# Routing the last two batches earlier, with fewer operations, in a cross-attention and mixture-of-experts kernel

**Profile.** One profiled execution on the slowest core, in us unless ns is written; L12 is line 12 of the kernel. 1 busy time (PEld: TensorE's weight loads), 2 busy tenths in 40 slices (PEclk: granted clock), 3 DMA queues, 4 the chain that ended last, 5 costly groups with the idle time before them and its releaser, 6 DMA issues.

```text
span 547.9 us, 10456 instructions
## 1 busy us (share of the span) xinstructions
PE 483.2 (88%) x3400; PEld 441.9 (81%) x3400; DVE 389.9 (71%) x893; ACT 307.2 (56%) x561; POOL 316.6 (58%) x317
## 2 busy tenths in 40 slices
PE   6999997979999999999999886797875999999942
PEld 5577776879999999999999886696865999998831
DVE  3655557658679798898978788588661667654786
ACT  4456566365655748484755829275542787774310
POOL 5578776363736776676774658124777666674000
PEclk9799998989999999999999889698896999999976
DMA  7237029999999941101024253465446666634952
GB/s 221 78 107 246 32 81 305 328 341 339 306 325 335 338 178 45 43 28 61 2 87 172 88 188 120 115 188 177 155 152 186 186 190 204 191 129 159 406 194 77
DMA packets 33913, 97.32 MB, mean 178 GB/s; under 512 B 5213, under 2 KB 22469, under 8 KB 33093
## 3 DMA queue, kind: packets, MB, share of 16 engines
q1 hardware_dynamic: 26389, 76.43, 43.3%
q0 software_dynamic: 6912, 19.93, 9.7%
q10 hardware_dynamic: 560, 0.30, 0.5%
HBM read 74.33 MB, written 60.06 MB: 245 GB/s over the span
## 4 chain that ended last, share of the span: by engine, by line
PE 56%; DVE 14%; ACT 8%; issue 6%; POOL 6%; DMA 6%; SPq 2%; DVEq 0%; POOLq 0%; ACTq 0%
PE bank L499 38%; PE bank L713 6%; PE bank L536 4%; POOL slots L1915 4%; DVE acc L1684 3%; DMA zg<-slots 3%; PE bank L556 3%; PE bank L763 2%; POOL choices L1932 2%; DMA slots<-zrow,slot_row 2%; DVE qnT_lo L374 1%; ACT hf L1022 1%; ACT qnT_hi L989 1%; DMA kv_z<-in_ctx 1%; SPq L435 1%
## 5 line engine op out<-in xcount | busy, mean ns | idle before, releaser
L1932 POOL DMA_INDIRECT choices<-ybuf,dest_tile x80 | 77.3, 966 | 43.9 <-ACT ybuf L1150 27.7
L1915 POOL DMA_INDIRECT slots<-zrow,slot_row x64 | 72.1, 1126 | 31.1 <-issue 19.0
L1821 POOL TENSOR_TENSOR rs_n<-rs_n,half 128x16 f32<-128x16 f32 (+1 forms) x24 | 70.3, 2931 | 2.0
L499 PE MATMUL bank<-ew,zTr_hi 128*128 x320 | 63.0, 295 | 0.4 <-DVE hp L1660 0.4
L499 PEld LDWEIGHTS bank<-ew,zTr_hi 128*128 128x128 f32 x320 | 52.5, 201 | 0.8 <-issue 0.7
L499 PE MATMUL bank<-ew,zTr_lo 128*128 x160 | 46.8, 293 | 0.0
L499 PE MATMUL bank<-xnT_hi,w_hi 128*128 128x256 f32 x128 | 38.9, 304 | 3.6 <-DVE xnT_lo L374 3.2
L713 PE MATMUL bank<-w_hi,h_hi 128*128 128x256 f32 x128 | 38.5, 301 | 2.9 <-DVE h_lo L374 1.6
L763 PE MATMUL bank<-ident,zg 128*128 128x128 f32 x160 | 27.2, 298 | 14.2 <-DMA zg<-slots 14.0
L374 DVE TENSOR_TENSOR zTr_lo<-bank,zTr_hi 128x512 fp32r<-128x512 f32 x40 | 27.5, 688 | 15.3 <-ACT zTr_hi L1130 13.4
L499 PE MATMUL bank<-W_hi,qnT_hi 128*128 128x256 f32 x128 | 37.2, 291 | 1.1 <-DVE qnT_lo L374 1.1
(11 more groups left out here) (241 smaller groups left out, 1629.9 us busy)
## 6 DMA issues: line engine op xcount, KB each, us to landing
slots<-pad_block SPq DMA_DIRECT2D x16, 2304.0 KB, 23.2
zg<-slots SPq DMA_DIRECT2D x80, 144.0 KB, 2.2
fin<-choices SPq DMA_DIRECT2D x16, 512.0 KB, 10.9
ew_raw<-in_experts SPq DMA_DIRECT2D x16, 384.0 KB, 4.1
qn<-in_L_xattn_w SPq DMA_DIRECT2D x4, 512.0 KB, 4.7
acc<-in_x SPq DMA_DIRECT2D x4, 512.0 KB, 5.7
out<-acc SPq DMA_DIRECT2D x4, 512.0 KB, 3.3
choices<-ybuf,dest_tile POOLq DMA_INDIRECT x80, 2.4
```

Source lines behind the costliest of these rows:

```text
L499: last = pe.matmul(out_, a, b, start=(n == 0 and m == 0), stop=(n == len(chunks) - 1 and m == 2))
L1821: return pool.tensor_tensor(dst, dst, half[0:dst.shape[0], 0:n], ALU.pow)
L1915: pool.indirect_dma_start(slots, bass.IndirectOffsetOnAxis(slot_row[:, a % 2, TOPK * t + j:TOPK * t + j + 1], 0), zrow[:, a % 2, t, :], No ...
L1932: pool.indirect_dma_start(choices, bass.IndirectOffsetOnAxis(dest_tile[:, k % 8, t:t + 1], 0), ybuf[k % 8][:, t, :], None).then_inc(y_out[ ...
```

**Old kernel.**

| | before |
|---|---|
| time, median of 3 runs | 548.07 us (547.31 to 549.53) |
| the profiled execution | 549.6 us, span 547.9 us |
| PE busy | 483.2 us (88%) |
| DVE busy | 389.9 us (71%) |
| POOL busy | 316.6 us (58%) |
| ACT busy | 307.2 us (56%) |
| PE busy from 375 to 390 us, 390 to 405 us, 405 to 420 us | 12.42, 12.11, 4.97 us of 15 |
| PE busy from 460 to 480 us | 19.81 us of 20 |
| PE and DVE busy from 530 to 540 us | 4.34 and 9.72 us of 10 |

**Reference program.**

```python
x = x + xattn(_layernorm(x), ctx)            # x is 8 x 256 x 256; attention over 77 rows, then an MLP of 1024
z = _layernorm(x)                            # 2048 tokens of 256
scores = sigmoid(z @ router_weight.T)        # 16 experts in 4 groups
sc = scores + e_bias
group_scores = sum(top_k(sc.reshape(T, 4, 4), 2)[0], axis=-1)
gidx = top_k(group_scores, 2)[1]             # two groups stay
tidx = top_k(where(mask_of(gidx), sc, 0.0), 4)[1]
tw = take_along_axis(scores, tidx); tw = 2.5 * tw / (sum(tw) + 1e-20)
routed = sum over the 4 chosen experts of tw * down(silu(gate(z)) * up(z))   # inner size 128
shared = mlp(z)                              # two shared experts of inner size 128
x = x + routed + shared
```

**Patch.** Batch 6 is routed (`group_scores` to `slot_rows`) and scattered ahead of the first pair. The last z norm is moved to stand behind the first two pairs' z halves; batch 7 is routed in pairs 2 to 5, and the second plan is made in pairs 6 to 9 instead of 9 to 12. GpSimd scatters all of batch 6 before the first products, and all of batch 7 after five pairs' products. The group scores take three operations instead of five, the slot rows two instead of three (the regions' offsets now come through the matmul of the positions), the count of tiles three instead of five. The experts' splits and some operations of batches 5 to 7 change places. At the end, the first shared gate and up products are issued between the last pairs' stages, the shared product alternates between two pairs of banks, and for blocks 0 to 2 TensorE adds the fourth plane of `choices` in PSUM by a matmul with the identity, so that VectorE adds three planes there and four in the last block, ahead of the shared product.

```diff
+        chosen = sb("chosen", [P, (TT + 1) * NB + 1, E], BF16)
+        minus_region = sb("minus_region", [P, E], BF16)
...
-                    terms = [(tri, selb[:, TT * a + t, :])]
+                    terms = [(tri, chosen_by(a)[:, t, :]), (ones, chosen_before(a))]
                     if t:
-                        terms.append((ones, selb[:, TT * a, :]))
-                    if a:
-                        terms.append((ones, sel_sum[:, a, :]))
+                        terms.append((ones, chosen_by(a)[:, 0, :]))
                     for n, (u, v) in enumerate(terms):
                         last = pe.matmul(out_, u[:], v, start=n == 0, stop=n == len(terms) - 1)
                 if a == FIRST_NB - 1 or a == NB - 1:
                     pe.wait_ge(sum_made, 1 + a // (NB - 1))
-                    last = pe.matmul(cnt_at(a // (NB - 1)), ones[:], sel_sum[:, a + 1, :], start=True, stop=True)
+                    pe.matmul(cnt_at(a // (NB - 1)), ones[:], minus_region[:], start=True, stop=False)
+                    last = pe.matmul(cnt_at(a // (NB - 1)), ones[:], chosen_before(a + 1), start=False, stop=True)
...
             def down(tb):
                 pe.wait_ge(hT_split, SH * (tb + 1))
                 if tb == 0:
                     pe.wait_ge(y_copied, PAIRS)
-                else:
-                    pe.wait_ge(y_added, tb)
-                for t in range(TPB):
-                    last = product(bk2(4)[:, t * D:(t + 1) * D],
-                                   lambda n: [w[:, (SH * tb + n) % 4, t * P:(t + 1) * P] for w in hT],
-                                   lambda n: [esh[:, n, s, 2 * D:3 * D] for s in range(2)], range(SH))
+                elif tb > 1:
+                    pe.wait_ge(y_added, tb - 1)
+                for m in range(2):
+                    for t in range(2 * m, 2 * m + 2):
+                        for n in range(SH):
+                            for i, (a, w) in enumerate(passes([u[:, (SH * tb + n) % 4, t * P:(t + 1) * P] for u in hT],
+                                                              [esh[:, n, s, 2 * D:3 * D] for s in range(2)])):
+                                last = pe.matmul(y_bank(tb)[:, t * D:(t + 1) * D], a, w, start=t == 2 * m and n == 0 and i == 0,
+                                                 stop=tb == TB - 1 and t == 2 * m + 1 and n == SH - 1 and i == 2)
                 last.then_inc(dn_raw, 1)
+
+            def add_plane(tb):
+                pe.wait_ge(fin_in[tb], 16 * TOPK)
+                for m in range(2):
+                    last = pe.matmul(y_bank(tb)[:, m * BLK:(m + 1) * BLK], ident[:], fin[tb][3][:, m * BLK:(m + 1) * BLK],
+                                     start=False, stop=True)
+                last.then_inc(plane_added, 1)
...
             logits(5)
             mlp_up(6, 3)
             attend(7)
+            positions(5)
             mlp_down(6, 0)
-            positions(5)
             middle_transposes(7)
             mlp_down(6, 1)
             mlp_up(7, 0)
...
             last_transposes(6)
             mlp_up(7, 3)
             plan_rows(0)
+            logits(6)
             mlp_down(7, 0)
-            logits(6)
             mlp_down(7, 1)
+            positions(6)
             tile_transposes(0)
             tile_transposes(1)
             for k in range(PAIRS + 2):
                 if k < PAIRS:
                     tile_gate_up(k)
+                if k == PAIRS:
+                    up(0, 0)
                 if 0 <= k - 1 < PAIRS:
                     tile_hidden(k - 1)
                 if k + 2 < PAIRS:
                     tile_transposes(k + 2)
+                if k == PAIRS + 1:
+                    up(0, 1)
                 if 0 <= k - 2 < PAIRS:
                     tile_down(k - 2)
+                if k == 0:
+                    last_transposes(7)
                 if k == 1:
-                    last_transposes(7)
-                if k == 3:
-                    positions(6)
                     logits(7)
-                if k == 7:
+                if k == 4:
                     positions(7)
-                if k == 11:
+                if k == 8:
                     plan_rows(1)
-            for o in range(SH):
-                up(o, 0)
-                up(o, 1)
+            up(1, 0)
+            up(1, 1)
             for tb in range(TB):
                 if tb + 1 < TB:
                     for o in range(SH * (tb + 1), SH * (tb + 2)):
                         up(o, 0)
                         up(o, 1)
+                if tb:
+                    add_plane(tb - 1)
                 down(tb)
...
+                if k == 0:
+                    z_copy(7)
                 if k == 1:
-                    z_copy(7)
+                    scores(7)
                 if k == 2:
                     expert_hi(14)
-                if k == 4:
-                    scores(7)
+                if k == 5:
...
-                link(dve.tensor_tensor(biased[:], score[:], ebias.unsqueeze(1).broadcast_to([P, TT, E]), ALU.add))
-                v = biased[:].rearrange("p t (q c) -> p (t q) c", c=2)
-                dve.tensor_tensor(cand[:, :, :, 1:3].rearrange("p t g a -> p (t g) a"), v[:, :, 0].rearrange("p (q a) -> p q a", a=2),
-                                  v[:, :, 1].rearrange("p (q a) -> p q a", a=2), ALU.add)
-                link(dve.tensor_tensor(larger.rearrange("p t g a -> p (t g a)"), v[:, :, 0], v[:, :, 1], ALU.max))
-                link(dve.tensor_tensor(cand[:, :, :, 0], larger[:, :, :, 0], larger[:, :, :, 1], ALU.add))
-                link(dve.tensor_reduce(gs, cand, AX.X, ALU.max))
+                link(dve.tensor_tensor(biased[:], score[:].rearrange("p t (g i) -> p (t g) i", g=GROUPS).unsqueeze(2).broadcast_to([P, TT * GROUPS, 2, EG]),
+                                       ebias.rearrange("p (q i) -> p q i", i=EG).unsqueeze(2).broadcast_to([P, TT * GROUPS, 2, EG]), ALU.add))
+                link(dve.tensor_tensor(pair_sums, biased[:, :, 0, :].unsqueeze(2).broadcast_to([P, TT * GROUPS, 2, EG]), next_bias, ALU.add))
+                link(dve.tensor_reduce(gs.rearrange("p t g -> p (t g)"), pair_sums, AX.XY, ALU.max))
...
             def slot_rows(a):
                 dve.wait_ge(pos_raw, a + 1)
                 dve.wait_ge(c_made, a + 1)
-                if a == FIRST_NB:
-                    dve.wait_ge(score_made, NB)
                 if a > 1:
                     dve.wait_ge(scattered[a % 2], 16 * TT * TOPK * (a // 2))
-                link(dve.tensor_tensor(masked[:], pos_at(a).rearrange("p (t e) -> p t e", t=TT),
-                                       region_e.unsqueeze(1).broadcast_to([P, TT, E]), ALU.add))
-                link(dve.tensor_tensor(hit[:], onehot[:], masked[:].unsqueeze(2).broadcast_to([P, TT, TOPK, E]), ALU.mult))
...
             def plan_counts(i):
                 dve.wait_ge(pos_raw, (FIRST_NB, NB)[i])
                 dve.wait_ge(qnT_raw, 4 * NB)
-                link(dve.tensor_scalar(in_e[:], cnt_at(i), float((1 - P, 0)[i]), None, ALU.add))
-                steps = hit[:].rearrange("p t k e -> p (t k e)").rearrange("p (a b) -> p a b", a=E // 2)
-                for half_ in range(2):
-                    link(dve.tensor_tensor(steps, in_e[:, half_ * 8:half_ * 8 + 8].unsqueeze(2).broadcast_to([P, 8, E]),
-                                           r128.unsqueeze(1).broadcast_to([P, 8, E]), ALU.is_gt))
-                    link(dve.tensor_reduce(T_e[:, half_ * 8:half_ * 8 + 8], steps, AX.X, ALU.add))
+                link(dve.tensor_scalar(in_e[:], cnt_at(i), (0.25 - P / 2, P / 2 - 0.75)[i], 1.0 / P, ALU.add, ALU.mult))
+                link(dve.tensor_scalar(in_e[:], in_e[:], float(3 << 22), None, ALU.add))
+                link(dve.tensor_scalar(T_e[:], in_e[:], float(3 << 22), None, ALU.subtract))
...
             def add_shared(tb):
-                dve.wait_ge(dn_raw, tb + 1)
+                dve.wait_ge(dn_raw if tb == TB - 1 else plane_added, tb + 1)
                 a = acc[:, BB * tb:BB * (tb + 1), :].rearrange("p b n -> p (b n)")
-                dve.tensor_tensor(a, bk2(4), a, ALU.add).then_inc(y_added, 1)
+                dve.tensor_tensor(a, bk2(4 + 2 * (tb % 2)), a, ALU.add).then_inc(y_added, 1)
 
             def add_choices(tb):
                 a = acc[:, BB * tb:BB * (tb + 1), :].rearrange("p b n -> p (b n)")
                 dve.wait_ge(fin_in[tb], 16 * TOPK)
-                if tb < 3:
-                    dve.wait_ge(y_added, tb + 1)
-                for j in range(TOPK):
-                    last = dve.tensor_tensor(a, fin[tb][j][:], a, ALU.add)
-                    if j < 3 or tb == 3:
-                        link(last)
-                return last
+                for j in range(TOPK if tb == TB - 1 else TOPK - 1):
+                    link(dve.tensor_tensor(a, fin[tb][j][:], a, ALU.add))
...
+            h_low(6, 3)
+            combine_weights(5)
             attended(7)
             attended_variance(7)
-            h_low(6, 3)
-            combine_weights(5)
```

(145 more changed lines are left out.)

33 lines of the change are left out of this document (11 added, 22 removed).

**Estimate beforehand.** It took TensorE as the limit up to 345 us and VectorE from 516 us. Gains of 13 us in the pairs, 5 us at the end and 0.5 us make 18.5 us; less a GpSimd margin, 530 us, between 523 and 539 us.

**After the run.** The edit saved 3.6% of the run time.

The kernel took 547.72 us before the change and 528.49 us after it (medians of four runs each): 19.2 us less. The ratio, which is estimated from all runs and not from the two medians, is 0.9635, with a 95% interval of 0.9605 to 0.9666. The profiled executions have spans of 547.9 and 527.5 us.

The account below looks back on a forecast made before the run.

Parts of the forecast that it names:

- The wait for tile 32's load goes: In the first sixteen pairs: the one 10.0 us wait for tile 32's load, behind batch 7's scatter, was expected to go.
- Of the other 12 us I count 5 us gained: In the first sixteen pairs: of 12 us lost to VectorE's routing and planning chains, half of which stays, 5 us gained.
- Pair 0 starts some 2 us later: Ahead of the pairs: batch 6's routing fits mostly into VectorE's 4.59 us idle; four expert splits move behind it, delaying pair 0.
- That makes 5 us: At the end: three of sixteen plane adds move to TensorE, 3.7 us, and earlier adds close gaps of about 1.5 us.
- Another 0.5 us: At the front of the end: feeding the first shared products into the drain of the pairs gains about 0.5 us.
- The margin for GpSimd: An unsized deduction from the 18.5 us gain, because GpSimd's 96 indirect DMAs fill most of the pairs' time.

**Why the prediction was right in its sum and wrong in its parts.**

The experts work on tiles of 128 rows, two to a pair, in 40 pairs; a pair takes 2.80 us when nothing holds it up. GpSimd issues the indirect DMAs that scatter a batch's rows into the experts' table, and later each pair's products out of it. At the end VectorE adds the sixteen planes of these products, and the shared experts' product, to the residual.

The main cause of the gain is where the routing and scattering of batches 6 and 7 stand. With only those places put back, the kernel took 545.56 us instead of 528.49 us; the ratios to the kernel before, 0.9925 against 0.9635, make 16 us of it. The prediction named 530 us, from 13 us gained in the pairs and 5.5 us at the end. The traces have 19.9 us in the pairs and 0.3 us at the end; kernels with one of the two put back, by their times, have 16 us for the places and 3.5 us for the end. By both, the first term was too small and the second too large. It is the traces that show this; the intervals of the times, 12 to 20 us and 1 to 6 us, would hold the predicted terms too. That the sum of 18.5 us came so near the measured 19.2 us is luck.

- **The wait for tile 32's load goes: right.** Tile 32, the first of pair 16, is the first that needs the rows of batches 6 and 7. TensorE stood 10.0 us for it before; after the change no wait for a tile's load is over 2.0 us, and among the first sixteen pairs none is over 0.5 us. GpSimd issues batch 7's last scatter at 388.5 us instead of 410.4 us. With batch 7's scatter put back behind seven and eight pairs' products, and nothing else, the wait was 4.6 us and the kernel took 533.58 us.
- **"Of the other 12 us I count 5 us gained": this is the step that was mis-sized.** The prediction counted 22 us lost in the first sixteen pairs, took 10 us of it as the wait for the load, and the rest as VectorE's chains of routing and planning, of which half would stay. The loss itself was counted short: the products at 418.45 us, which it took for pair 16's, end in the silu at 422.32 us, which is pair 15's. So its 67.1 us held fifteen steps and not sixteen. From pair 0's silu on ScalarE to pair 16's the traces have 71.4 us before and 51.5 us after; at 2.80 us a pair that is 26.6 us lost before and 6.7 us after. So the change recovers 19.9 us there, not 10 and 5; besides the wait of 10.0 us it is 9.9 us of 16.6, where the prediction had 5 of 12. The 19.9 us are 5.6 us from pair 7 to 8, 5.2 us from pair 11 to 12, 11.7 us from pair 14 to 15, less 2.6 us that the other pairs take longer.
- **Not all of the rest was VectorE's chains.** Ahead of the step from pair 11 to 12, VectorE had idled 2.9 us, until an earlier product's scatter freed the index buffer that it wanted to fill. With batch 6's scatter put back behind two pairs' products on GpSimd alone, such a wait took 8.5 us and the kernel took 534.64 us. Pair 7 to 8 does look like VectorE's own: with either scatter put back alone it took 2.8 and 3.4 us, with VectorE's routing put back too 6.2 us. The two moves of a scatter by itself cost 4.8 and 5.6 us; how the 16 us divide between VectorE's chains and both scatters acting together was not isolated.
- **The clock was left out of the sum.** In the three slowest pairs before, the granted clock was 0.63 to 0.79, because TensorE ran part of them at 1.2 GHz after it had stood; the same pairs after have 1.00. TensorE was idle for 2.5, 2.9 and 10.0 us in them, and 5.6, 5.2 and 11.7 us came back. Part of that is the clock: the same 26 matmuls of pair 14 to 15 kept TensorE busy for 5.17 us before and 3.03 us after.
- **"Pair 0 starts some 2 us later": about half of that, and hidden in these two traces.** Pair 0's silu starts at 353.90 us, before at 354.02 us. It follows VectorE's last residual add, which came at 344.33 us after the change and at 345.56 us before, and anywhere from 341.5 to 346.9 us in the traces of the six kernels with one thing put back or moved. Pair 0's silu stands 9.4 to 9.7 us behind that add in all six kernels that route batch 6 ahead of the pairs, the changed one among them, and 8.5 and 8.9 us behind it in the two that don't: 0.5 to 1.2 us lost. Whether the routing also moves the add itself is not told by one trace of each.
- **Fewer operations: rightly not counted.** With the longer operations put back in the new places the kernel took 527.54 us, the same within the intervals.
- **"That makes 5 us" at the end: too large.** The prediction took three of sixteen plane adds off VectorE (3.7 us) and counted gaps of 1.5 us closed. VectorE did lose work: 34.7 us busy from the last pair's silu to the last add instead of 38.4 us. But it idled instead. The change put the split of the last block's z behind three plane adds and a shared product; TensorE waited 1.84 us for it, ran at a granted clock of 0.61 for the next 4.4 us, and VectorE then stood 3.63 us for TensorE's products. TensorE also took on about 1.3 us of identity products for each of three blocks, in front of the shared product that it owed. With that one split moved ahead of the adds, the same stretch of the trace fell from 53.0 to 49.7 us, though the measured time, 527.60 us, can't be told from the change's. With the old end put back the kernel took 531.57 us, 3.5 us by the ratios. The traces show 0.3 us of that within the end where the clock fell and 1.8 us where it didn't; the rest stays open.
- **"Another 0.5 us" from feeding the drain: not in the first shared product, but in the second.** VectorE's first shared product starts 6.6 us after the last pair's silu before, and 6.7 us after. ScalarE's silu for it stands in its queue right behind the scaling of the last pair's products, which starts at 476.07 us; the silu starts at 476.80 us. The second shared product starts 9.3 us after the last pair's silu before, and 8.7 us after.
- **The margin for GpSimd** was not needed at the end of the pairs. Its last product is issued 9.2 us after the last silu, before 8.7 us.

**What to carry to other kernels.**

Read a wait along the queue that ends it: the load that TensorE stood for, and the buffer that VectorE stood for, both hung on the order of indirect DMAs on one engine that looked half idle. When such a queue takes 1.27 us for each issue and a pair of tiles takes 2.80 us with two issues, only some 0.26 us are left over in each pair, so an extra issue takes about five pairs to make up (an estimate from these two times), and what others wait for belongs ahead of it, before the steady stretch begins. When work is moved off the last busy engine, look for which small operation another engine waits on behind it: taking 3.7 us of work from VectorE shortened the end by only 0.3 to 1.8 us in the traces while one split stood behind the adds.

**What the runs showed of the hardware.**

Five of the traced kernels have the change's end unaltered, and in each TensorE waits 1.84 us for the last split of z, ahead of the seventh of the eight shared gate products. In two of them a low clock followed (0.61 over 4.4 us), in three it did not (1.00). These are stretches right after that wait, first of the changed kernel, then of the one with the longer operations put back (columns: the stretch, its length, busy time of PE, PEld, DVE, ACT and POOL with the number of instructions, granted clock, DMA share, GB/s):

```profile
499.00:503.40 4.40, 4.40 (x12) 3.51 (x13) 1.06 (x1) 0.60 (x1) 0.00 (x0) 0.61 1.02 409
```

```profile
498.20:502.00 3.80, 3.77 (x17) 3.12 (x18) 1.77 (x2) 0.60 (x1) 0.00 (x0) 1.00 1.03 410
```

Twelve matmuls ran in 4.4 us at 0.61, seventeen in 3.8 us at 1.00. From the last pair's silu to the last add the two traces with the low clock took 53.0 us and the other three 51.4 to 51.5 us. So one profile of an end like this can't be read more finely than about 1.6 us.

An indirect DMA's issue on GpSimd took 0.96 us nearly always, but two of batch 5's took 4.15 and 5.16 us. From 332 to 341 us VectorE worked without a gap, and all but some 0.8 us of it was splits of expert weights and of the MLP's hidden rows. GpSimd's and then VectorE's timeline before:

```profile
332.18 4.15 POOL L1915 DMA_INDIRECT slots<-zrow,slot_row  x1 [0.30 <-issue]
336.64 5.16 POOL L1915 DMA_INDIRECT slots<-zrow,slot_row  x1 [0.30 <-issue]
```

```profile
336.81 1.82 DVE L374 TENSOR_TENSOR ew<-ew_raw,ew 128x768 fp32r<-128x768 f32 x2
338.55 0.68 DVE L374 TENSOR_TENSOR h_lo<-hf,h_hi 128x512 fp32r<-128x512 f32 x1
339.15 1.82 DVE L374 TENSOR_TENSOR ew<-ew_raw,ew 128x768 fp32r<-128x768 f32 x2
```

The second issue ends at 341.8 us, 0.8 us after the last of these splits. The Trainium skill, GPSIMD Engine Reference, section Key points, says that GpSimd shares its SBUF interfaces with VectorE and contends with VectorE instructions that have two SBUF inputs. These splits have two, and the traces agree as far as a coincidence can: in each of the other seven one of batch 5's issues took 3.17 to 3.19 us (in one trace a second took 4.34 us), beside about 2.5 us of VectorE work with two SBUF inputs. Other issues ran beside up to 0.9 us of such work and still took 0.96 us, and no run here took the splits away.
